# VectorE's sum of the last chunk's text group moved ahead of the wait for the logarithms, in a cross-attention over eight cores

### What does this kernel compute?

```python
# x (16, 128, 320), ctx (16, 128, 512); 20 heads of 16; a core takes 2 of the 16 rows
q = heads(x @ to_q_w)
for group, keys in (("text", 77), ("object", 4), ("others", 4), ("image", 43)):
    s = q @ heads(ctx_group @ to_k_w_group).T / 4       # scale 1/sqrt(16)
    p = softmax(s)                                      # each group has a softmax of its own
    h += p @ heads(ctx_group @ to_v_w_group)
out = merge(h) @ to_out_w + to_out_b + x
```

### Which lines change?

VectorE's program is reordered. The wait for the last chunk's exponentials and the text sum now come directly behind `first_sums(2)` and ahead of the wait for ScalarE's logarithms. The image sum stays where it was, and nothing stands any longer between chunk 1's masked additions and the inversion. The number and size of the instructions are the same.

```diff
             last_differences(0)
             first_sums(3)
             first_sums(2)
+            dve.wait_ge(exp_2, 1)
+            nc.vector.tensor_reduce(of_unit(z_g, 4, 0), of_group(p_2, 0), AX_X, ALU.add).then_inc(sum_2, 1)
             dve.wait_ge(z_log, 1)
             logs = view(z_g[:, 0, 1, 0, :], (NC * 2 * HP * B, 2), (1, 2 * HP * B))
             nc.vector.tensor_scalar_mul(logs, logs, -1.0 / SCALE).then_inc(z_step, 1)
@@
             for size in range(2):
                 nc.vector.tensor_tensor(group_rows(1, 2 * size), view(m_g[:, size, 1, 0, :], (HP * B, 2), (1, HP * B)),
                                         view(z_g[:, size, 1, 0, :], (HP * B, 2), (1, HP * B)), ALU.add).then_inc(z_row, 1)
-            dve.wait_ge(exp_2, 1)
             nc.vector.tensor_reduce(of_unit(z_g, 4, 1), of_group(p_2, 1), AX_X, ALU.add).then_inc(sum_2, 1)
             maxima_beside_queries(1)
-            nc.vector.tensor_reduce(of_unit(z_g, 4, 0), of_group(p_2, 0), AX_X, ALU.add).then_inc(sum_2, 1)
             dve.wait_ge(sum_2, 2)
             dve.wait_ge(sum_small, 1)
```

### Where does the old version spend its time?

The page is one execution under the profiler, slowest core; times in us unless marked ns, Lnnn a source line. Parts: engine busy times, 40 slices in busy tenths (PEclk is TensorE's granted clock), DMA queues, the critical chain, the costliest instruction groups (busy, mean ns, idle before and its releaser), DMA issues.

```text
span 45.4 us, 1388 instructions; the slowest of 8 cores (44.8 to 45.4 us)
## 1 busy us (share of the span) xinstructions
PE 40.0 (88%) x566; PEld 30.1 (66%) x566; DVE 27.9 (61%) x76; ACT 20.4 (45%) x39; POOL 18.7 (41%) x45
## 2 busy tenths in 40 slices
PE   0999699999899997999999999999997799999500
PEld 0999565848699985749888438433895775786300
DVE  0770514145764969899596999957999991000800
ACT  0730163395200004279007699994959676004000
POOL 4994000999009997000899617000019940000000
PEclk9999999999999999999999999999999999999999
DMA  0179979999999999999989896200000000000062
GB/s 0 16 250 246 131 206 311 296 271 268 304 334 358 307 299 321 316 348 339 334 317 293 263 225 187 94 20 0 0 0 0 0 14 0 0 0 0 0 227 62
DMA packets 3397, 7.89 MB, mean 174 GB/s; under 512 B 384, under 2 KB 1536, under 8 KB 3392
## 3 DMA queue, kind: packets, MB, share of 16 engines
q1 hardware_dynamic: 3168, 7.59, 57.5%
q10 hardware_dynamic: 224, 0.23, 1.7%
HBM read 7.49 MB, written 0.33 MB: 172 GB/s over the span
## 4 chain that ended last, share of the span: by engine, by line
PE 55%; DMA 20%; DVE 8%; SPq 4%; issue 4%; ACT 2%; DVEq 1%
DMA wk<-in_wk 20%; PE ps L392 6%; PE ps L340 5%; PE ps L355 5%; PE ps L400 5%; PE ps L416 5%; PE ps L366 5%; PE ps L498 5%; PE ps L387 3%; PE ps L442 2%; PE ps L452 2%; PE ps L428 2%; ACT pT L690 2%; PE ps L477 2%; DVE p L843 2%
## 5 line engine op out<-in xcount | busy, mean ns | idle before, releaser
L906 POOL TENSOR_TENSOR s<-s,m_g 128x616 f32<-128x616 f32 (+1 forms) x4 | 3.8, 992 | 3.8 <-ACT s L612 3.8
L332 PE MATMUL ps<-xq,wq 128*128 128x256 f32 (+1 forms) x18 | 5.1, 409 | 0.4 <-DVE wq L776 0.4
L504 PE MATMUL ps<-zeros 128*128 128x64 bf16 x76 | 4.2, 242 | 1.1 <-DVE zeros L760 1.1
L504 PEld LDWEIGHTS ps<-zeros 128*128 128x128 bf16 x76 | 4.1, 131 | 1.1 <-DVE zeros L760 1.1
L332 PEld LDWEIGHTS ps<-xq,wq 128*128 128x128 f32 (+1 forms) x18 | 3.0, 190 | 2.1 <-ACT wq L639 0.7
L623 ACT ACTIVATE pT<-ps 128x1024 f32<-128x1024 f32 x4 | 3.9, 1016 | 0.5 <-PE ps L442 0.5
L355 PE MATMUL ps<-cc,wkh 128*128 128x154 f32 (+1 forms) x24 | 3.9, 304 | 0.2 <-DVE wkh L758 0.2
L752 DVE TENSOR_TENSOR res<-ps,xb 128x160 f32<-128x160 f32 (+1 forms) x3 | 1.0, 374 | 4.5 <-PE ps L498 4.5
L758 DVE COPY wkh<-wk 128x256 f32<-128x256 f32 x8 | 2.8, 400 | 1.5 <-DMA wk<-in_wk 1.5
L355 PEld LDWEIGHTS ps<-cc,wkh 128*128 128x128 f32 (+1 forms) x24 | 3.1, 172 | 0.8 <-DVE wkh L758 0.4
L919 POOL TENSOR_TENSOR p<-p_small,z_g 128x32 f32<-128x32 f32 x2 | 1.0, 516 | 5.7 <-DVE z_g L840 5.7
(11 more groups left out here) (104 smaller groups left out, 86.7 us busy)
## 6 DMA issues: line engine op xcount, KB each, us to landing
wks<-in_wks SPq DMA_DIRECT2D x2, 640.0 KB, 11.1
wv<-in_wv SPq DMA_DIRECT2D x2, 640.0 KB, 15.5
wvs<-in_wvs SPq DMA_DIRECT2D x2, 640.0 KB, 15.4
wk<-in_wk SPq DMA_DIRECT2D x4, 256.0 KB, 8.9
xq<-in_xq SPq DMA_DIRECT2D x2, 288.0 KB, 5.2
cc<-in_cc SPq DMA_DIRECT2D x1, 512.0 KB, 7.5
wo<-in_wo SPq DMA_DIRECT2D x2, 160.0 KB
xn<-in_xn SPq DMA_DIRECT2D x1, 320.0 KB, 14.2
```

The costliest lines, as they stand in the source:

```text
L332: mm = nc.tensor.matmul(turned_at(c), wq[rows, k, c * 128:(c + 1) * 128], xq[k][:, 0:T2], start=(k == 0), stop=(k == 1))
L504: nc.tensor.matmul(ps[:, 7, 0:WARM], zeros[:, :], zeros[:, 0:WARM], start=True, stop=True)
L906: nc.gpsimd.tensor_tensor(of_group(s_1[:, n - 2, :, :], g), of_group(s_1[:, n - 2, :, :], g), over_keys(m_g, n, g), ALU.add).then_inc(s_su ...
```

### How long did it take before?

| | before |
|---|---|
| median of 3 runs | 47.4 us (46.74 to 50.47) |
| profiled execution | 47.31 us |
| its span, slowest core | 45.4 us (cores 44.8 to 45.4) |
| TensorE busy | 40.0 us, 88% |
| VectorE busy | 27.9 us, 61% |
| ScalarE busy | 20.4 us, 45% |
| GpSimd busy | 18.7 us, 41% |

### What was expected?

TensorE was taken to set the time, except a 0.60 us hole before the last chunk's transposes, ended by VectorE's normalisation. 47.4 - 0.35 + 0.05 = 47.1 us, put at 47.05 us; range 46.55 to 47.5 us.

### What happened to the run time?

Change in run time: -0.66%.

The kernel now takes 46.73 us (median of 20 runs, 46.41 to 47.41), against 47.12 us before (20 runs). The ratio is 0.9934, with a 95% interval of 0.9908 to 0.9960: a small gain, clear of noise, of about 0.31 us (0.0066 x 47.12). The two medians differ by more, 0.39 us, because they take in every run, while the ratio compares fast runs alone and leaves out slow ones, in which some cores ran longer than in the rest. The 47.4 us of the three runs shown above lay above the median of 20 runs of the same kernel.

The account below looks back on a forecast made before the run.

Parts of the forecast that it names:

- It fits the gap: VectorE ahead of the logarithms: the 0.78 us text sum fits 0.80 us idle almost exactly; scaling slips at most 0.1 us.
- The feared way to a slower kernel: VectorE's gap: a longer sum pushes scaling and chunk 1's exponentials some 0.5 us; about 47.6 us; no chance of its own.
- Only part of it arrives: Last chunk's transposes: normalisation done about 0.75 us earlier, but chunk 1's first exponential limits TensorE's gain to 0.35 us.
- Two small terms: Ahead of the transposes: first exponential taken as 0.97 us, and about 0.1 us from its end to TensorE's start.
- It is kept to the end: TensorE behind the transposes: works nearly without a hole until the last output, so the 0.35 us should be kept.
- The level was too high: Whole kernel: starting from 47.4 us, the likeliest median after the change was put at 47.05 us.
- Its sum: Whole kernel: 47.4 us less 0.35 us won, plus 0.05 us for a slip of the scaling, gives 47.1 us.
- The further step from 47.1 to 47.05 us: Whole kernel: likeliest median set at 47.05 us because 46.74 us was seen before the change too.

### Why the prediction held, and which numbers in it were off

**The cause.** The change gains because VectorE's text sum, 0.78 us long, stood between chunk 1's masked additions and the inversion, on the only path that ended TensorE's wait ahead of the last chunk's transposes. Moved ahead of the wait for the logarithms, it runs where VectorE was idle. The transposes start 0.34 us earlier in the stage on all eight cores (4.40 instead of 4.74 us behind the product that precedes the stage), the last output 0.31 us, and the measured ratio of 0.9934 is 0.31 us off 47.12. With the sum repeated at its old place, the one in the gap kept, the transposes were back at 4.74 us and the ratio was 1.0004. With the image sum in the gap instead, which had stood in a wait for TensorE, nothing was gained: 4.74 us and 0.9997.

**It fits the gap.** The prediction put 0.78 us of work into 0.80 us of idle time and allowed the logarithms' scaling a slip of up to 0.1 us. It did not slip at all: 0.21 us behind that product before and after. The fit was less tight than it looked. The scaling starts 0.89 us behind the start of the text sum, and in a kernel with both sums ahead of the wait for the logarithms the image sum started 0.70 us behind the text sum, although the text sum's record lasts 0.78 us. So 0.19 us of the gap was left. That the gap matters was right: with the image sum added there the scaling slipped by 0.23 us and the transposes by 0.22 us. The feared way to a slower kernel, by which the sum would push the scaling of the logarithms and all behind it by half a microsecond, did not come about.

**Only part of it arrives.** The normalisation is done about 0.8 us earlier, and the prediction held that TensorE would get 0.35 us, because the first exponential of chunk 1 ends late. That was the step that decided the size, and it measured 0.34 us. TensorE's hole fell from 0.60 to 0.25 us and is now ended by ScalarE. With the image sum done a second time between the additions and the inversion, 0.53 us of added VectorE work, the last output came only 0.02 us later; the trace still names ScalarE as what ended the wait, but TensorE started 0.15 us behind VectorE's last product, just as before the change, so by this step it was VectorE again. With half of that exponential left out, which took 0.60 us in place of 1.03, the transposes came 0.32 us earlier still, while the same cut without the change moved them by nothing. That the forecast 0.35 us came so close was in part luck. Two small terms were off by 0.06 us each and cancelled: the exponential takes 1.03 us, not the 0.97 us that is half of the pair's 1.94, and TensorE starts 0.04 us behind its end, not 0.1. A single step of 0.1 us between engines fits neither engine here: behind VectorE's last product TensorE started after 0.15 us.

The Trainium skill, "ScalarE: Activation LUTs", section "What ACT_TABLE_LOAD costs", gives an activation with immediate scale and bias as 186 ns and 0.833 ns a column, with back-to-back ones overlapping by about 93 ns. By it the exponential takes an estimated 1.04 us, the halved one 0.61 us and the pair 1.99 us. The traces agree to 0.01 us for the single ones, with 1.03 and 0.60 us, and to 0.05 us for the pair, with 1.94 us. Two exponentials of 1.03 us in a record of 1.94 us overlap, so half of the pair's record is no duration of either.

**It is kept to the end.** The prediction said that what TensorE wins there nothing gives back. Nearly so: 0.34 us at the start of the transposes are 0.31 us at the last output. The difference appears at once, in the transposes' record, 1.09 us instead of 1.06; why it is longer was not tested.

**The level was too high.** The prediction started from the 47.4 us of three runs and said 47.05 us; 20 runs each give 47.12 us before and 46.73 us after. Its sum took off 0.35 us and put 0.05 us back for a slip that did not happen; what it left out was the 0.03 us lost behind the transposes. So its net 0.30 us meets the measured 0.31 us partly by luck. The further step from 47.1 to 47.05 us was a guess at the base, and the base was 0.28 us too high all the same: a median of three runs that lie between 46.74 and 50.47 us is a weak base for a difference of 0.3 us. The result lies inside the stated range, 46.55 to 47.5 us, and within 2%, as forecast; but that range holds the 47.12 us of the kernel before as well, so it would have held no gain at all. What bears the prediction out is the 0.34 us inside the stage.

### What carries over to other kernels?

Work moved into an idle stretch of an engine is won only if it leaves a chain at its old place: compare what ended the wait behind the old place, and read on to the wait that ends second, since that one caps the gain. The steps from the end of each engine's work to the start of the waiting one can differ, here 0.15 us behind VectorE and 0.04 us behind ScalarE, so where two waits end within a tenth of a microsecond, compare the steps and don't trust the name of the releaser alone. When changes are worth tenths of a microsecond, measure distances inside one core from the last event that the change can't reach; here they agree to 0.02 us on eight cores whose starts differ by 0.7 us. Check on every core that this event itself was not late: in one kernel, with half of chunk 1's first exponential left out, it was late on one core, by 0.57 us against ScalarE's logarithm. When a second piece of work is to go into the same gap, count the step from start to start, not the records' durations.

### What did the runs show that I had not expected?

A VectorE reduction whose result nothing waits for overlaps in its record with the next instruction by about 0.09 us. With both sums ahead of the wait for the logarithms, the next instruction started 0.70 us behind the start of the text sum (616 columns) and 0.42 us behind that of the image sum (344 columns). Where the next instruction, the inversion, waits for the sum, the steps were 0.82 us for the text sum (before the change) and 0.53 us for the image sum (done a second time in front of the inversion). So that wait cost an estimated 0.11 to 0.12 us; no run took the wait alone out. I had missed the two parts of this once each: I counted the image sum in front of the inversion at 0.42 us, and the text sum in the gap at its whole record.

The Trainium skill, "Vector Engine (DVE) Microarchitecture Reference", section "5.2 Measured stream behaviour on trn2", puts built-in operations with one or two sources at 1.0417 ns a column and about 75 ns an instruction after queue overlap, measured there on integer data. By it the steps are an estimated 0.72 and 0.43 us, and these traces, with float sums, agree to 0.02 us (0.70 and 0.42).

The time outside the longest core's span is not always the same: 1.95 us for the kernel before, and 2.22 us for the same kernel with half of an exponential left out, which has one more semaphore and one more GpSimd instruction. That was most of what turned an unchanged stage into a ratio of 1.0065, and its cause is open. A ratio of half a per cent needs the trace beside it.
